# Pre-LN transformer layer on eight cores: moving K/V work within its PSUM bank, three W2 cast batches, and LayerNorm's statistics

## What was changed

Three things change. In the tables of the attention schedule, for blocks from 13 on, V and its copy come one iteration later, and for blocks from 12 on K's transpose comes at 22 instead of 16 iterations after K's product (blocks are 9.25 iterations apart from block 16 on). Of the cast batches, those from 5 on are issued every 60 iterations instead of every 43, batches 13 to 15 are issued once the last part of Wo has landed, and Wo's load is issued at iteration 548 instead of 542. In stage one, VectorE does the copy of a transposed chunk and the query work of its slot ahead of the next chunk's statistics, and ScalarE does its half of the copy ahead of scaling the next chunk.

```diff
--- before.py
+++ after.py
@@ -92,14 +92,14 @@
 
 
 KB = {kb_of(i): i for i in range(64)}
-V_AT = {k_at(i, 2, 4, 5): i for i in range(64)}
-VE_AT = {k_at(i, 3, 5, 6): i for i in range(64)}
+V_AT = {k_at(i, 2, 4, 5 if i < 13 else 6): i for i in range(64)}
+VE_AT = {k_at(i, 3, 5, 6 if i < 13 else 7): i for i in range(64)}
 RED_AT = {k_at(i, 3, 6, 8): i for i in range(64)}
 NORM_AT = {k_at(i, 4, 7, 9): i for i in range(64)}
 
 
 def k_tr(i):
-    return k_at(i, 8, 13, 15 if i < 12 else 16)
+    return k_at(i, 8, 13, 15 if i < 12 else 22)
 
 
 IT0 = -28
@@ -522,14 +522,18 @@
             g.memset(vt[1][:, :, :, 128:129], 1.0).then_inc(s_ones, 1)
             for it in range(0, NIT):
                 key_part(it)
-                if it % 43 == 20 and 5 + it // 43 < 16:
-                    cast_batch(5 + it // 43)
-                if it == 542:
+                if it % 60 == 20 and 5 + it // 60 < 13:
+                    cast_batch(5 + it // 60)
+                if it == 548:
 
                     g.wait_ge(s_T, TIDX[0, 63] + 1)
                     g.wait_ge(s_V, 64)
                     for q in range(4):
                         load_cast(wo[q], wo_h[q], d_wo[q])
+
+            g.wait_ge(d_wo[3], 16)
+            for i in range(13, 16):
+                cast_batch(i)
 
 
 
@@ -584,9 +588,9 @@
 
             stats(0)
             factors(0)
+            ln_copy(0)
             stats(1)
             factors(1)
-            ln_copy(0)
 
             v.wait_ge(s_sin, 2)
             v.tensor_copy(view(sk, 0, [[1, 256]]), tb_s)
@@ -688,16 +692,16 @@
 
                 if m in LN_PREP:
                     factors(LN_PREP[m])
-                if m in LN_STAT:
-                    stats(LN_STAT[m])
+                for c in LN_TR.get(m, []):
+                    ln_copy(c)
                 if kind == "q":
                     if n >= QKV0:
                         key_steps(its_of(n)[0:2])
                     q_post(n)
                     if n >= 2:
                         q_copy(n - 2)
-                for c in LN_TR.get(m, []):
-                    ln_copy(c)
+                if m in LN_STAT:
+                    stats(LN_STAT[m])
                 if kind == "q":
                     if n == 32:
                         bound_squared()
```

## The program it belongs to

```python
# x: (8, 2048, 2048) f32; D=2048, H=16 heads of DK=128, DL=512, DR=64, D_FF=8192
q = rmsnorm(ln(x) @ wq)                    # per head; rope on the first 64
latent = ln(x) @ w_kv_down                 # 2048 -> 512
v = latent @ wv
k = rmsnorm(concat(rope(latent @ w_k_rope), latent @ w_k_nope))
attn = softmax(causal(q @ k.T / sqrt(DK)))
x = x + (attn @ v) @ wo
h = ln(x) @ W1.T                           # 2048 -> 8192
a = gelu(clip(round(h / 0.1), -32768, 32767) * 0.1)
x = x + a @ W2.T                           # 8192 -> 2048
```

## The kernel as it stood

| what | value |
|---|---|
| time, median (range) of 3 runs | 2899.71 us (2896.62 to 3298.3) |
| profiled execution: its own time / span of its slowest core | 2890.91 / 2889.4 us |
| PE busy, whole span | 2755.4 us (95%) |
| PE busy, 0 to 75 us | 32.95 of 75 us |
| PE busy, 450 to 550 us (attention with K/V) | 87.70 of 100 us; POOL 72.35, ACT 71.11, DVE 45.46 |
| PE busy, 760 to 860 us (attention's end) | 88.66 of 100 us; ACT 79.36, POOL 38.44 |
| PE busy, 890 to 1100 us (Wo) | 210.00 of 210 us; DMA share 0.36 |
| PE busy, 1100 to 2889 us (feed-forward) | 1785.89 of 1789 us |
| DMA share, 450 to 760 us | 1.00 to 1.01 |

### Its profile

One profiled execution on the slowest core, in us unless ns is written; L12 is line 12 of the kernel. 1 busy time (PEld: TensorE's weight loads), 2 busy tenths in 40 slices (PEclk: granted clock), 3 DMA queues, 4 the chain that ended last, 5 costly groups with the idle time before them and its releaser, 6 DMA issues.

```text
span 2889.4 us, 42836 instructions; the slowest of 8 cores (2879.8 to 2889.4 us)
## 1 busy us (share of the span) xinstructions
PE 2755.4 (95%) x15360; PEld 1355.6 (47%) x15360; DVE 868.5 (30%) x1958; ACT 709.7 (25%) x1320; POOL 363.8 (13%) x625
## 2 busy tenths in 40 slices
PE   4999978888888999999999999999999999999999
PEld 2544445555563444444444444444444444444444
DVE  5635644444433444331001332001332001332000
ACT  4633357676681112111000111000111000111000
POOL 0000357776620000000000000000000000000000
PEclk9999999999999999999999999999999999999999
DMA  8798879999995335445665445655445565445562
GB/s 192 160 114 118 105 99 107 110 110 111 116 164 152 146 146 175 153 153 164 199 196 166 153 152 167 197 189 175 153 153 167 178 198 181 153 152 167 182 197 95
DMA packets 109546, 445.42 MB, mean 154 GB/s; under 512 B 13472, under 2 KB 13600, under 8 KB 101152
## 3 DMA queue, kind: packets, MB, share of 16 engines
q1 hardware_dynamic: 89856, 335.58, 35.5%
q0 software_dynamic: 9984, 90.19, 25.3%
q10 hardware_dynamic: 9504, 16.91, 1.7%
HBM read 499.25 MB, written 100.66 MB: 208 GB/s over the span
## 4 chain that ended last, share of the span: by engine, by line
PE 86%; POOL 6%; issue 2%; DVE 2%; DVEq 1%; ACT 1%; DMA 1%; another core or an unknown queue 0%; POOLq 0%; ACTq 0%; SPq 0%
PE b L1210 15%; PE s L1210 15%; PE b L1182 15%; PE s L1182 15%; PE s L1135 8%; PE s L959 7%; PE b L1106 2%; PE s L1075 2%; PE s L945 2%; POOL krs L504 1%; POOL ktokb L506 1%; POOL w2b L437 1%; PE b L995 1%; PE b L1006 1%; DMA xa<-x 1%
## 5 line engine op out<-in xcount | busy, mean ns | idle before, releaser
L908 ACT ACTIVATE act<-t 128x512 bf16<-128x512 f32 x256 | 161.0, 629 | 1382.9 <-DVE t L777 1382.9
L1210 PE MATMUL b<-wr,act 128*128 128x512 bf16 x2048 | 443.3, 379 | 0.0
L1210 PE MATMUL s<-wr,act 128*128 128x512 bf16 x2048 | 443.3, 379 | 0.0
L1182 PE MATMUL b<-qT,wr 128*128 128x512 bf16 x2048 | 442.4, 379 | 0.0
L1182 PE MATMUL s<-qT,wr 128*128 128x512 bf16 x1984 | 428.5, 379 | 0.0
L891 ACT ACTIVATE pt<-s,nb 128x1024 bf16<-128x1024 f32 x320 | 317.2, 1028 | 122.0 <-PE s L1075 75.1
L1210 PEld LDWEIGHTS b<-wr,act 128*128 128x128 bf16 x2048 | 200.4, 98 | 241.6
L1210 PEld LDWEIGHTS s<-wr,act 128*128 128x128 bf16 x2048 | 200.4, 98 | 241.6
L1182 PEld LDWEIGHTS b<-qT,wr 128*128 128x128 bf16 x2048 | 200.4, 98 | 241.6
L1182 PEld LDWEIGHTS s<-qT,wr 128*128 128x128 bf16 x1984 | 194.1, 98 | 233.9
L959 PE MATMUL s<-wq,ln1T 128*128 128x512 bf16 x1024 | 238.3, 386 | 20.7 <-ACT ln1T L820 11.1
(11 more groups left out here) (127 smaller groups left out, 1843.7 us busy)
## 6 DMA issues: line engine op xcount, KB each, us to landing
wr<-w2b SPq DMA_DIRECT2D x256, 512.0 KB, 3.3
wr<-w1b SPq DMA_DIRECT2D x252, 512.0 KB, 3.2
w1b<-w1p POOLq DMA_DIRECT2D x64, 512.0 KB, 29.8
w2b<-w2p POOLq DMA_DIRECT2D x64, 512.0 KB, 49.2
xa<-x SPq DMA_DIRECT2D x16, 1024.0 KB, 8.5
xd<-x SPq DMA_DIRECT2D x16, 1024.0 KB, 4.9
x2s<-xd SPq DMA_DIRECT2D x16, 1024.0 KB, 4.0
xr<-x2s SPq DMA_DIRECT2D x64, 256.0 KB, 5.1
```

Source lines behind the costliest of these rows:

```text
L908: s.activation(act[:, a_pos(fc), :], t2[fc % 2], AF.Gelu_apprx_tanh, scale=0.1).then_inc(s_gel, 1)
L1182: mm = t.matmul(bank[4 * (tb % 2) + fc % 4], wt[:, dc * 128:(dc + 1) * 128], qT[:, dc, tb * 512:(tb + 1) * 512], start=(dc == 0), stop=(dc ...
L1210: return t.matmul(bank[b0 + tcl], act[:, col, tcl * 128:(tcl + 1) * 128], wt[:, fs * 512:(fs + 1) * 512], start=(fc == 0), stop=(fc == 63))
```

## On the chip

New time over old: 1.0075, so slower.

The changed kernel took 2919.11 us (median, fastest 2914.24) against 2899.71 us: a ratio of 1.0075, 95% interval 1.0052 to 1.0097. It is slower, by 0.5 to 1.0%. The profiled execution's slowest core has a span of 2917.4 us against 2889.4 us.

The account below looks back on a forecast made before the run. TensorE, busy 95% of the span, was taken to bound the kernel, so only its waits could be won: 22 + 10 + 8 + 4 - 6 = 38 us off 2899.7, so 2862 us, range 2844 to 2884.

Parts of the forecast that it names:

- 44 us of gains: TensorE's waits: 22 us for GpSimd's K and 10 us for V's copy in attention, 8 us for Wo's load, 4 us in stage one.
- 6 us of losses: 3 us for slower reloads of x, and 3 us where ScalarE, VectorE and the bank meet in the new spacing.
- the term for the slower reloads: Wo stage: reloads of x, 4.9 us when queues are free, take longer beside casts; three buffers cover most, 3 us lost.
- strongest way to slower: Wo stage: store and reload stretch to about 35 us, half of casts' 100 us lost; about 2920 us; slower by over 2% 0.03.
- the term of attention: Attention: K's transposes wait less for GpSimd, 22 us off 27.1, and for V's copy, 10 us off 12.4.
- stage one, 4 us: Stage one: the new order frees the chunk copies, which cost TensorE 20.7 us, but delays statistics; 4 us gained.
- the wait for Wo's load, 8 us: End of attention: with three batches less ahead, Wo lands before attention ends; 8 us off the first product's 10.5 us wait.
- the smaller number of casts among the keys: Attention: transposes also wait less when GpSimd issues 8 cast batches instead of 11 among the keys; part of the 22 us.

## Looking back

### Why the prediction was wrong

The prediction was 2862 us, 38 us off the time of before: 44 us of gains against 6 us of losses. Measured were 2919 us, 19 us on top of it.

**The main cause: a burst of casts beside the reloads of x.** The three batches of W2 casts that the change moved behind Wo's load, 24 DMAs queued within 11.5 us, ran beside the stores and reloads of x in the Wo stage, and they are the whole loss. With these casts left out the kernel took 2853.3 us (ratio 0.9834), and the products with Wo took 233.5 us from first to last; with them, 2919.1 us and 299.0 us. The difference, 65.5 us in this stage, is 60.2 us of TensorE waiting for VectorE to add chunks of x that had not arrived, and some 5 us of products behind the idle stretches that ran at the lower of TensorE's two clock levels (on the slowest core 20 of them, up to 634 instead of 379 ns; the granted clock averaged 0.74 from 890 to 960 us, where PE was busy 31.31 of 70 us).

**The step that failed** is the term for the slower reloads: chunks of x go through three buffers in the Wo stage, and I wrote "three buffers cover most of it: 3 us lost". That term measured 65.5 us. I compared the work: about 100 us of all DMA engines, beside a share of 0.36 of a stage of some 240 us, and it fits. But a sum of shares says nothing on the order in which packets are served. From 860 to 980 us a store or a reload was outstanding all the time, and still the casting queue had 86.9% of the engines' time and the queue of stores and loads 12.7%. Their packets, 704 and 599, are not alike: 416 of them are under 512 B, semaphore writes of 4 bytes. With data the trace holds 353 of 32 KB for the casts, 4.71 us each on average, and 534 for the others, nearly all of 8 KB and 0.45 us each: about three of these for every two of the casts. A chunk of 1 MB is 128 packets of 8 KB, 8 for each engine, so on each engine it sits through some 5.3 casting packets, which makes 5.3 x 4.71 + 8 x 0.45 = about 29 us, an estimate; measured were 33.7 us for the first store and 31.8 us for a reload, where 4.0 and 4.9 us had been usual. The Trainium skill states such an order in "DMA: Bandwidth & Descriptors", section "Queues, rings and completion order": each DMA engine goes round the queues that have work, one packet at a time. That packets of both queues passed all along agrees with it; whether a packet of that page is a record of this trace is not shown, so the ratio of three to two neither confirms nor refutes it.

**Why three buffers were too few.** A chunk takes 14.7 us of TensorE (13.81 + 0.89 us in the chain of work that ended last), so a buffer has about 29 us, the time of the other two chunks, for its store and reload. SyncE issues these in one order and waits for each store before the reload into its buffer: in the chain of the changed kernel stand a store of 33.7 us, 53.3 us until the next store had landed, and a reload of 31.8 us, one behind the other. The prediction had a row that warned of it, 17.4 us for 512 KB beside casts against about 3.3 us, and used it only in its strongest way to slower, where it gave 35 us for a chunk and "about 2920 us". The kernel before held a plainer one: its first three chunks of x are loaded together, beside casts, and the slowest of them took 62.7 us (issue of the three, then time to landing of all 32 transfers of x's chunks and stores: min, median, max us).

```profile
L385 SPq DMA_DIRECT2D xd<-x x3: 328/664/741, 771.6 to 772.8; - x3
...
DMA to landing us min/median/max: 3.9/4.8/62.7
```

The path to slower is the one that occurred, by its mechanism, but that its 2920 us came so near to 2919.1 us is in part luck: it took 50 us for the loss in the Wo stage, where 65.5 us were lost, and it let VectorE eat the gain of attention by waiting for late squares, where attention kept its gain. I gave slower by over 2% a chance of 0.03, and though 0.75% is within 2%, my range ended at 2884 us. The size in my own rival had come from a row and the 3 us from none.

**Most of the cost is the burst, not the work.** With the same 24 DMAs issued in pairs behind twelve successive chunks, the kernel took 2868.9 us (ratio 0.9892), with 7.4 to 15.1 us of waiting on the additions and a Wo stage of 251.1 us: 17.6 us of cost remain of the 65.5 us. With the burst put behind the Wo stage instead, TensorE waited 91.7 us for the first streamed weights of the feed-forward part, and the kernel took 2951.9 us, with some 100 us lost in that part. So the same burst has no one price: in both places it cost what the transfers that TensorE needed next lost to it.

**What was right, and where luck helped.** The gains had the right size: with the three batches left out they amount to about 46 us (2899.0 to 2853.3 us) against the 44 us forecast. For the term of attention, 32 us, the traces show 28.7 us; for stage one, 4 us, they show 3.4 us; for the wait for Wo's load, 8 us, the Wo stage without casts is 5.4 us shorter than before (238.9 to 233.5 us). The two waits of K's transposes fell as forecast: that for GpSimd from 27.1 to 7.8 us and that for V's copy from 12.4 to 0.8 us. Moving the casts without the new spacing left them at 20.2 and 14.1 us, so it was mainly the spacing that cured them, and little of it the smaller number of casts among the keys, to which I had given a part. But the time of attention did not follow the waits. The spacing alone, casts as before, took 29.8 us off the sum of the two waits (37.5 to 7.7 us) and made attention only 17.1 us shorter. The casts moved alone made it 11.2 us shorter, with that sum as before (38.1 us; all three are medians of the eight cores). I took all 32 us from the two waits; that 28.7 us came out is in part luck. Why so little of the spacing's 29.8 us reached the time, and where the 11.2 us come from, stays open.

**A premise that I had not seen.** I took the terms of attention and of Wo's load as independent. They are not: with the spacing and the order of statistics alone, casts as before, attention was 17 us shorter and the time the same (ratio 0.9995, 0.9974 to 1.0016). On core 2 the Wo stage began 28.8 us earlier and ended at 1112.6 instead of 1113.0 us, because Wo's load still came through behind the casts: its last part landed 887.1 us into the span, against 885.1 us before. TensorE waited 14.4 to 22.3 us for that load on the eight cores, against 0 to 10.5 us before. The DMA engines were full of casts in attention in the kernel before (share 1.00 to 1.01 from 450 to 760 us), so a shorter attention did not make the casts end sooner, and their end, no longer TensorE, set when the Wo stage could go on. Here the spacing pays only if casts leave attention, and casts that leave have to go where nothing waits behind them.

What stays open: how the 65 us divide between the sharing of the DMA engines and SyncE's single order of stores and reloads. A kernel that issues the stores from another queue was not tried. The parts of the change in stage one were not timed by themselves either, and what the paced casts' remaining 17.6 us consist of was not taken apart.

### What to carry to other kernels

Free share of the DMA engines in a stage is no measure of what may be moved there: ask instead how long one transfer that something waits for takes while the moved ones are queued, take that from a row where both ran together, and set it against the slack of its ring of buffers. Background transfers are issued in small groups tied to the progress of the stage, not all at once. And before taking time out of a stage, look for what else has to be ready at its end: here a full DMA queue gave the whole gain back.

### What the hardware showed that was not expected

A queue of large casting packets takes nearly the whole of the engines from a queue of smaller ones, even when it gets fewer packets through: with 353 packets of 32 KB against 534 of mostly 8 KB served in 120 us, the split of time was 86.9% to 12.7%. A casting DMA of the burst took 87.0 us to land (median), one issued in pairs 13.2 us, and for all its depth the burst moved only half as much again: 11.57 MB in 120 us against 7.87 MB, while the queue of stores and loads fell from 12.04 to 4.35 MB.
